# A six-layer Perceiver kernel: tiles normalised inside the running stage instead of in passages between stages

## What was changed

The passages are gone. Each tile is prepared in four steps (r1 to r4), put into successive slots of the running stage: statistics and the reciprocal root of that tile alone, the normalised tile with its two bf16 parts written side by side (`xr`), one DMA that turns it (instead of TensorE), and one DMA that stores it. The DRAM scratch is doubled, so a stage writes one half while the other is read. The next stage's weights are loaded and split, and its first fills done, inside the last slots of the stage before; for that the arena has a new map in which the neighbours' buffers lie apart. To make room, the buffers of turned probabilities (`xpT`, `pT`) shrink from four to two, and `xt` and `xn` from four to two. The self and feed-forward stages are no longer loops but written out; of a cross stage's four heads only the middle two are in a loop. The first stage starts with its first four tiles, and the last stage's weight and row scales are worked out during the stage before.

```diff
-XT = 4
+XT = 2
...
-        scratch = nc.dram_tensor("xn_scratch", (NT, P, 2, KC, P), BF16).ap()
+        scratch = [nc.dram_tensor(f"xn_scratch{i}", (NT, P, 2, KC, P), BF16).ap() for i in range(2)]
...
+        xn = sb("xn", [P, XT, D], F32)
+        xr = sb("xr", [P, XT, 2, D], BF16)
         wstage = sb("wstage", [P, 2, 2048], F32)
...
-        wk = cv([2, KC * P], BF16)
-        wv = cv([2, KC * P], BF16)
-        wo = cv([2, 8 * D], BF16)
...
-        vl = cv([2, 2, GB * P], BF16)
-
...
+        class CrossBufs:
+            pass
+
+        xb = {X0: CrossBufs(), X1: CrossBufs()}
+        for c, early, low, mid, late in ((X0, 0, None, None, None), (X1, 12392, 28776, 55872, 59968)):
+            w, m = xb[c], KC * c.nh * c.hd
...
+                w.xpT = cv([2, c.pairs, 3, P], BF16, 43584)
+            else:
+                w.wq = [Carve(mid)([m], BF16, late), Carve(low)([m], BF16, 34816)]
+                cv = Carve(late)
+                w.wk, w.wv = cv([2, KC * c.hd], BF16), cv([2, KC * c.hd], BF16, 62016)
+                w.q = Carve(34816)([2, 2, GB * c.nh * L], BF16, 43008)
+                w.wo = Carve(43584)([2, c.nh * D], BF16, 51776)
+                cv = Carve(51776)
+                w.v, w.vl = cv([2, 2, GB * c.hd], BF16), cv([2, 2, GB * c.hd], BF16, mid)
+                w.kT = Carve(62016)([2, 2, GB, KEYS], BF16, 65088)
+                w.xpb = Carve(65088)([2, c.pairs, 2 * KEYS], BF16, 69184)
+                cv = Carve(0)
...
+        btop = Carve(62016)([4, D], BF16)
+        w, cv = ab[A0], Carve(43584)
+        w.sw = {n: cv([2, KC, D], BF16, 59968) for n in ("wq", "wk", "wv", "wo")}
+        cv = Carve(0)
...
-        def cross_first(c):
-
-            ahead = [n for u in (2, 3) for n, _ in c.early[u] + c.late[u]]
-            own = [("cin", k, U) for U in (0, 1) for k in range(KC)] + [("xin", 0, 0), ("xin", 0, 1)]
-            own += [("ctx", k, 0) for k in range(KC)] + [("cin", k, 2) for k in range(KC)]
-            own += [("fill", n, 0) for n in range(c.nf)] + [("ctx", k, 1) for k in range(KC)]
-            own += [("scores", 0, 0), ("exp", 0, 0), ("norm", 0, 0)] + [("fill", n, 1) for n in ahead[0:2]]
-            own += [("scores", 1, 0), ("exp", 1, 0), ("top", 0, 0), ("norm", 1, 0)] + [("fill", n, 1) for n in ahead[2:]]
-            own += [("scores", 2, 0), ("exp", 2, 0), ("top", 1, 0), ("norm", 2, 0)]
-            return own + cross_slot(c, 0, 0, False)
...
+        def opening():
+
+            first = each(X0, "load", 0, [0, 1]) + each(X0, "cin", 0) + [rows("rest", 0, 0), rows("bz", 0, 0)]
+            first += [rows("r1", 0, 0), rows("r1", 1, 0)] + each(X0, "w", 0, [0]) + [rows("r2", 0, 0), rows("r2", 1, 0)]
+            first += each(X0, "load", 0, [2]) + [rows("r3", 0, 0), rows("r3", 1, 0), rows("r4", 0, 0), rows("r4", 1, 0)]
+            first += each(X0, "xin", 0, [0]) + each(X0, "w", 0, [1]) + each(X0, "load", 0, [3]) + each(X0, "ctx", 0) + each(X0, "w", 0, [2])
+            first += [rows("r1", 2, 0), rows("r1", 3, 0)] + each(X0, "fill", 0, [0]) + [rows("r2", 2, 0), rows("r2", 3, 0)] + each(X0, "fill", 0, [1])
+            first += [rows("r3", 2, 0), rows("r3", 3, 0), rows("r4", 2, 0), rows("r4", 3, 0)] + each(X0, "xin", 1, [0]) + each(X0, "cin", 1) + each(X0, "cin", 2)
+            first += each(X0, "fill", 0, range(2, X0.nf)) + [rows(f"r{k}", t, 0) for k in (1, 2, 3, 4) for t in (4, 5)] + each(X0, "ctx", 1)
+            slots = [first] + cross_rest(X0) + cross_head(X0, 0, False)
+            for t in range(6, NT):
+                for k in range(4):
+                    slots[2 * t - 11 + k].append(rows(f"r{k + 1}", t, 0))
+            return slots
...
+        def self_stage(slots, c):
+
+            where, s = len(slots), STAGES.index(c) + 1
+            slots += [self_slot(c, U, u) for U in range(NG) for u in range(UNITS)]
+            return [(where + U * UNITS + 2 * n + 1, U * GT + n, s) for U in range(NG) for n in range(GT)]
...
+        def weights_in(slots, c, first, at):
+
+            slots[first] += each(c, "load", 0, [0, 1])
+            for n, where in enumerate(at):
+                slots[where] += each(c, "w", 0, [n])
+                if n + 2 < len(c.chunks):
+                    slots[where] += each(c, "load", 0, [n + 2])
+
+        def lead(slots, end, c, ahead):
+
+            for where, *what in ahead:
+                slots[end + where] += [(c, w, n, U, U % 2, 0, 0) for w, n, U in what]
+
+        def middle():
+
+            slots = []
+            finals = cross_last(slots, X0)
+            if layers > 1:
+                end = len(slots) - 1
+                weights_in(slots, A0, 2, [4, 8, 12, 16, 19, 20, 21, 22])
+                lead(slots, end, A0, [(-8, ("xg", 0, 0)), (-6, ("zero", 0, 0), ("fill", 0, 0)), (-5, ("fill", 1, 0)), (-4, ("xg", 0, 1)),
+                                      (-3, ("fill", 2, 0)), (-1, ("fill", 3, 0))])
+                slots += self_rest(A0, [(4, 0), (5, 0), (0, 1), (1, 1)])
+                at = len(slots)
+                finals += self_stage(slots, A0)
+            if layers > 2:
+                end = len(slots) - 1
+                weights_in(slots, F0, at + 1, [at + 5, at + 9, at + 13, at + 15, at + 16, at + 18, end - 3, end - 1])
+                lead(slots, end, F0, [(-7, ("xg", 0, 0)), (-5, ("fill", 0, 0)), (-4, ("fill", 1, 0)), (-3, ("xg", 0, 1), ("fill", 2, 0)),
+                                      (-2, ("fill", 3, 0)), (-1, ("fill", 4, 0)), (0, ("fill", 5, 0), ("fill", 6, 0), ("fill", 7, 0), ("norms", 0, 0))])
+                at = len(slots)
+                for t in range(NT):
+                    U, n = t // GT, t % GT
+                    slot = each(F0, "fill", U + 1, range(4 * n, 4 * n + 4)) if U + 1 < NG else []
+                    if n == 0 and U + 2 < NG:
+                        slot += each(F0, "xg", U + 2, [0])
+                    if U + 1 == NG and layers > 3:
+                        slot = each(X1, "fill", 0, range(4 * n, 4 * n + 4))
+                    if t > 0 and layers > 3:
+                        slot.append(rows("r1", t - 1, 3))
+                    slots.append(slot + each(F0, "down", U, [n]))
+            if layers > 3:
+                slots += cross_rest(X1)
+                slots[at + NT].insert(0, rows("r1", NT - 1, 3))
+                slots += cross_head(X1, 0, False)
+                for t in range(NT):
+                    for k in (2, 3, 4):
+                        slots[at + t + k - 1].append(rows(f"r{k}", t, 3))
+                weights_in(slots, X1, at + 1, [at + 4, at + 6, at + 8, at + 9])
+                slots[at + 8] += each(X1, "cin", 0)
+                slots[at + 10] += each(X1, "ctx", 0, [0, 1])
+                slots[at + 11] += each(X1, "ctx", 0, [2, 3]) + each(X1, "xin", 0, [0]) + each(X1, "cin", 1)
+                slots[at + 13] += each(X1, "ctx", 1, [0, 1]) + each(X1, "xin", 1, [0])
+                slots[at + 14] += each(X1, "ctx", 1, [2, 3])
+                slots[at + 15] += each(X1, "cin", 2)
+            lay_rows(slots, [r for r in finals if r[2] < layers])
+            return slots
...
+        def program(eng, makers):
+
+            steps = {c: makers[type(c)](T0[c], c) for c in STAGES[:layers]}
+            steps[None], steps[F1] = makers[None], makers[F1]
+
+            def play(slots):
+                for slot in slots:
+                    for c, *what in slot:
+                        steps[c](*what)
+            play(opening())
+            with eng.Fori(1, KV - 1) as h:
+                play(cross_head(X0, h, False))
+            play(middle())
+            if layers > 3:
+                with eng.Fori(1, KV - 1) as h:
+                    play(cross_head(X1, h, False))
+                play(closing())
...
-            def prep(t0, c):
-                nw, sent = len(c.chunks), 2
-                for n in (0, 1):
-                    chunk_in(t0, c, n)
-                split = 0
-                for what, f in prep_order(c):
-                    if what == "w":
-                        split += 1
-                    elif what == "tile":
-
-                        while sent < min(split + 2, nw):
-                            chunk_in(t0, c, sent)
-                            sent += 1
-                        sp.wait_ge(sm["proj_free"], 2 + t0["proj_full"] + f + 1)
...
+            def row_step(what, t, s, *_):
+                T = s * NT + t
+                slot = T % XT
+                if what == "rest":
+                    for n in range(1, NT // PREP_T):
+                        x_in_part(n)
+                elif what == "r3":
+                    sp.wait_ge(sm["xr_lo"], T + 1)
+                    if T >= XT:
+                        sp.wait_ge(xt_out[slot], 16 * (T // XT))
+                    sp.dma_start(xt[:, slot].rearrange("p s k t -> p (s k) t"),
+                                 xr[:, slot].rearrange("p s m -> p (s m)"), transpose=True).then_inc(xt_in[slot], 16)
+                elif what == "r4":
```

(143 more changed lines are left out.)

719 lines of the change are left out of this document (352 added, 367 removed).

## The computation

```python
# x: (32, 64, 512), ctx: (32, 128, 512), float32
x = x + L0_xattn(layernorm(x), ctx)   # 16 heads of 96, 4 key/value heads; keys are context and latents
x = x + L0_attn(layernorm(x))         # 32 heads of 16, causal, with biases
x = x + L0_ffn(layernorm(x))          # relu(x up)^2 down + gated fc1/expert/fc2 path, then a layernorm
x = x + L1_xattn(layernorm(x), ctx)   # 32 heads of 128, 4 key/value heads
x = x + L1_attn(layernorm(x))         # 32 heads of 16, 8 key/value heads, rotary, causal
x = x + L1_ffn(x)                     # rms norm, int8-like activations, ternary weights, gelu
```

## Baseline

| | before |
|---|---|
| median of 3 runs | 3236.44 us |
| profiled execution, its own time | 3230.83 us |
| its span | 3229.0 us |
| PE busy | 2724.3 us (84%) |
| PEld busy | 1948.9 us (60%) |
| DVE busy | 1597.2 us (49%) |
| ACT busy | 1498.8 us (46%) |
| POOL busy | 1403.4 us (43%) |
| PE in 40 slices, tenths | 3999999999578848994899999999999999656654 |
| DVE in 40 slices | 4444444454567762335434444344334444557777 |
| granted PE clock | 9999999999689968996999999999999999778876 |
| chain that ended last | PE 69%; DVE 11%; ACT 6%; issue 5%; POOL 4%; DMA 3% |

### Profiler output for the unedited kernel

The page is one execution under the profiler, slowest core; times in us unless marked ns, Lnnn a source line. Parts: engine busy times, 40 slices in busy tenths (PEclk is TensorE's granted clock), DMA queues, the critical chain, the costliest instruction groups (busy, mean ns, idle before and its releaser), DMA issues.

```text
span 3229.0 us, 70551 instructions
## 1 busy us (share of the span) xinstructions
PE 2724.3 (84%) x27219; PEld 1948.9 (60%) x27378; DVE 1597.2 (49%) x2859; ACT 1498.8 (46%) x3662; POOL 1403.4 (43%) x1311
## 2 busy tenths in 40 slices
PE   3999999999578848994899999999999999656654
PEld 2777777777455526662677667766776677344431
DVE  4444444454567762335434444344334444557777
ACT  2555555554344432222545555455555554324435
POOL 1555555554144422432444444444444444235553
PEclk9999999999689968996999999999999999778876
DMA  5354554442434351003244434443444332423332
GB/s 183 86 125 108 125 113 120 116 110 67 120 68 83 70 151 36 19 33 137 60 100 97 108 80 107 94 109 77 111 92 107 78 87 61 109 47 71 71 66 82
DMA packets 544329, 297.35 MB, mean 92 GB/s; under 512 B 452868, under 2 KB 460932, under 8 KB 544008
## 3 DMA queue, kind: packets, MB, share of 16 engines
q1 hardware_dynamic: 544008, 292.83, 37.5%
HBM read 158.54 MB, written 25.17 MB: 57 GB/s over the span
## 4 chain that ended last, share of the span: by engine, by line
PE 69%; DVE 11%; ACT 6%; issue 5%; POOL 4%; DMA 3%; SPq 0%; DVEq 0%; ACTq 0%; POOLq 0%
PE bank L1352 61%; PE bank L1442 6%; DMA arena<-arena 1%; DVE arena L1206 1%; DVE arena L362 1%; POOL arena L782 1%; PE bank L1368 1%; DVE arena L1201 1%; DVE arena L1196 1%; ACT arena L348 1%; POOL arena L814 1%; DVE arena L1096 1%; DMA xn_scratch<-arena 1%; POOL rstd L773 1%; ACT arena L892 1%
## 5 line engine op out<-in xcount | busy, mean ns | idle before, releaser
L1352 PE MATMUL bank<-arena 128*128 128x512 bf16 (+6 forms) x9266 | 1290.7, 296 | 87.5 <-DVE arena L1211 40.2
L1352 PEld LDWEIGHTS bank<-arena 128*128 128x128 bf16 (+2 forms) x9408 | 760.6, 100 | 564.1 <-issue 112.5
L1352 PE MATMUL bank<-xg,arena 128*128 128x256 bf16 (+1 forms) x7584 | 901.2, 277 | 79.5 <-DMA xg<-xn_scratch 41.8
L1352 PEld LDWEIGHTS bank<-xg,arena 128*128 128x128 bf16 (+1 forms) x7584 | 770.0, 106 | 173.8 <-issue 82.5
L782 POOL TENSOR_TENSOR arena<-arena 128x512 bf16<-128x512 f32 x256 | 302.1, 1182 | 543.3 <-ACT arena L892 543.2
L786 POOL TENSOR_TENSOR arena<-arena 128x384 f32<-128x384 f32 (+1 forms) x256 | 302.0, 1180 | 534.5 <-DVE arena L1123 534.4
L907 ACT ACTIVATE arena<-bank 128x512 bf16<-128x512 f32 (+3 forms) x384 | 211.7, 552 | 549.6 <-PE bank L1352 549.6
L1115 DVE TENSOR_TENSOR arena<-bank,arena 128x512 bf16<-128x512 f32 (+2 forms) x256 | 172.0, 672 | 422.7 <-ACT arena L907 422.7
L915 ACT ACTIVATE arena<-bank,arena 128x192 f32<-128x192 f32 x768 | 313.3, 420 | 46.6 <-DVE arena L1119 44.7
L1442 PE MATMUL bank<-arena 128*96 128x256 bf16 (+1 forms) x1280 | 253.1, 329 | 27.1 <-DMA arena<-arena 22.3
L928 ACT ACTIVATE arena<-bank 96x256 bf16<-96x256 f32 (+1 forms) x256 | 125.5, 490 | 306.3 <-PE bank L1442 302.2
(11 more groups left out here) (138 smaller groups left out, 2648.6 us busy)
## 6 DMA issues: line engine op xcount, KB each, us to landing
arena<-in_ctxT SPq DMA_DIRECT2D x256, 256.0 KB, 3.2
xg<-xn_scratch SPq DMA_DIRECT2D x176, 256.0 KB, 3.4
xn_scratch<-arena SPq DMA_DIRECT2D x80, 256.0 KB, 2.0
wstage<-in_L_xattn_Wq SPq DMA_DIRECT2D x8, 1024.0 KB
wstage<-in_L_xattn_Wo SPq DMA_DIRECT2D x8, 1024.0 KB
arena<-arena SPq DMA_TRANSPOSE x320, 3.7
X<-in_x SPq DMA_DIRECT2D x4, 1024.0 KB, 9.2
out_x<-X SPq DMA_DIRECT2D x16, 256.0 KB, 2.0
```

Of the source, the lines that this page charges most:

```text
L1352: mm = pe.matmul(ps, stat(s), mov(m), start=first and n == 0, stop=last and n == 2, skip_group_check=True)
```

## Measured

New time over old: 0.9656, so faster.

The changed kernel takes 3122.53 us (median of 4 runs, 3119.17 to 3125.90); the kernel before took 3235.68 us beside it. The ratio is 0.9656, 95% interval 0.9644 to 0.9669: 113 us, or 3.4%, faster. The forecast was 3045 us, with 3115 us as its upper end.

What follows compares the result with a forecast made beforehand. TensorE was taken as the bound inside the cross stages, but not between stages. From 3236 us, less 185, 20, 22 and 12, plus 48 for moved work, came 3045 us, range 2995 to 3115, chance 0.94 faster.

Steps and rivals of the forecast that it cites:

- 185 us of removed passages: Four passages between stages, 206 us in all: with weights split and first fills done ahead, about 185 us should go.
- 20 us for overlapping a stage's end with the next one's start: At each passage, overlapping the old stage's drain with the new pipeline's fill should give about 20 us more.
- 22 us at the opening: First fill, at 69 us before: with two tiles instead of sixteen ahead of it, expected some 22 us earlier.
- 12 us at the last stage: Last stage's start, statistics of 16 tiles and the weight scale from 3167 us on, loses about 12 us.
- term of 48 us for work moved into running stages: Running stages: 64 tile preparations, 24 weight splits and possible waits from halved buffers cost 48 us in all.
- the self stage is a chain: Self stages: latency chains, VectorE busy 162 of 220 us and TensorE 186, so moved work costs there; no separate size.
- hidden in the cross stages: Cross stages: most of the moved tile work and weight splits, up to about 2 us per split, hides there.
- The strongest way to the other side: Sync queue: late tile steps delay probabilities some 3 us in 80 or so slots, self stages stretch equally; about 3250 us.

## Looking back

### Why the prediction was wrong, and where it was right

The kernel did get faster, by 113 us (ratio 0.9656, 0.9644 to 0.9669), and for the reason forecast: the passages between stages, in which one stage was over and the next had not begun, are gone. From one stage's last output to the next stage's first took 109.2, 89.7, 122.9 and 114.0 us; now it takes 44.5, 27.0, 49.1 and 54.4 us, 261 us less. The opening gave 29 us and the last stage 7 us. What kept the gain at 113 us is that the running stages took 187 us back, the largest share of it by the tile steps that were put into them, VectorE's part above all: with that part alone left out the kernel took 3058.3 us, 64 us less. The forecast was 3045 us with an upper end of 3115; the time is 3122.5.

1. The gain was sized about right. The prediction summed 185 us of removed passages, 20 us for overlapping a stage's end with the next one's start, 22 us at the opening and 12 us at the last stage, 239 us. Measured were 297 us, of which 37 us were first fills that only changed place (with the fills put back behind the running stage, the stages before them were that much shorter), so 260 us. The opening gave 29 us for a term of 22, though not as forecast: the first fill came at 30.9 us, 38 us earlier, and the next had to wait for the second pair of tiles until 51.4 us. The last stage gave 7 us for a term of 12.

2. The failed step is the term of 48 us for work moved into running stages. Of the 187 us that these stages grew by, 37 are the fills; the other 150 us, three times the term, are the cost. That is the whole miss: 102 us too little cost, less 21 us of gain that was underestimated, against 110 us of gain in the two profiled executions where 191 were forecast. The two errors partly cancel, so the forecast missed by less than its cost term did.

3. The largest share of it is shown: with the tile steps of the four later stages left out, the kernel took 3032.3 us, so they cost 90 us (with them went some 30 us of VectorE's time for statistics that the kernel before already took inside its running stages). It is the engines' part and not the DMAs': with only the turning and storing DMAs left out it took 3121.8 us, no change. VectorE's new part alone (aggregate, epsilon, normalising) is worth 64 us (3058.3 us without it), more than the whole term of 48; GpSimd's is worth 12 us (3110.8 us without it). The other 13 us belong to none of these parts taken singly.

4. The cost is more than the added busy time; what stands behind a moved instruction counts too. The prediction said that the self stage is a chain with VectorE busy most of the time, and there it was right in kind: with VectorE's part left out the first self stage fell from 304.1 to 271.6 us. Those instructions (aggregate, epsilon, normalising) take 17 us of VectorE there, so the stage lost about twice their time. But the prediction does not name the feed-forward stage at all, where VectorE is idle for more than half the time. That stage lost 39 us to the tile steps (288.0 to 249.1 us without them). There ScalarE's copy of the normalised tile was queued ahead of the next projection's ReLU and waited 65.9 us in 15 tiles for VectorE, which came to it only after its own layernorm chain. Leaving out GpSimd's part left this wait at 65.9 us and brought 11 us; leaving out VectorE's part, and the wait with it, brought 28.7 us. In the two tiles with a large weight split in the same queue TensorE idled 5.22 us behind it, and 2.17 us without VectorE's part; in a tile without a split this wait held TensorE by as little as 0.39 us. How much of the 28.7 is the wait and how much VectorE's own 13 us of instructions was not separated. And 10 of the 39 us are not idle time: TensorE was busy 234.3 us at a granted clock of 0.91 with the tile steps and 224.1 us at 0.96 without them, for as many matmuls. The prediction had no term for this; no run kept the waits and restored the clock, so how the two hang together is not shown.

5. The weight splits were in the term of 48 us too, and they are not hidden in the cross stages as the prediction had it. Done twice, the 24 splits (four of them on ScalarE alone) made the stages that hold them 52 us longer, 2.2 us each, which is about VectorE's time for the largest (2.29 us). 21 us of these lie in the last heads of the cross stages, where TensorE is busy 88% and 94% of the time. This is the price of a second set and an estimate for the first; the first was not taken away. Tile steps (up to 90) and splits (up to 52) together come near the 150 us, but this is no clean sum: the first includes statistics that were there before, and the second was measured on copies. The second self stage's 9 us, where aggregate, epsilon and root tile by tile, four scale steps, the last stage's weight work, written-out code and halved buffers are new, were not taken apart.

6. The strongest way to the other side, one sync queue whose tile transfers hold back the probabilities, did not happen. The run without the turning and storing DMAs was as fast as the changed kernel, and TensorE's waits for turned probabilities in the first self stage, 10.9 us before, no longer show among its largest. The first three heads of the second cross stage, with half the buffers, took 915.3 us against 915.5. One place stays open: in the last head of the first cross stage these waits grew from 5.7 to 14.0 us; they were still 10.7 us without the tile transfers and 16.0 us without any tile step, so the tiles do not explain them. No run gave the halved buffers back.

### What to carry to other kernels

Taking a preparation passage away is worth what TensorE idled in it, but its instructions must then be priced by the queue they are put into: for each one, what stands behind it and how long it may wait for its own input. A copy placed ahead of the step that frees a bank can hold that bank while it waits, even on an engine that is idle most of the time. This suggests putting a moved step where its input is long ready, and behind, not ahead of, the step that TensorE needs next; no run here tried it. Overlapping the next stage's first fills was the smaller part here (24 us); the tiles' turning and storing transfers could be moved at no cost.

### What the runs showed of the hardware

VectorE's normalising of a 128x512 tile took 0.46 to 0.55 us in the first self stage and the feed-forward stage, but 2.12, 2.12 and 1.80 us in three cases in the first self stage. Each of these began while GpSimd's multiplication of 128x1024 (L956) ran, 1.83, 1.84 and 1.52 us before its end; in ten others VectorE began 0.16 us before GpSimd and took its usual 0.46 us. One of the long ones, with GpSimd's line behind it:

```profile
1015.66 0.63 DVE L381 TENSOR_TENSOR arena<-wstage,arena 128x512 bf16<-128x512 f32 x1
1016.20 2.12 DVE L1218 TENSOR_SCALAR xn<-X,meanvar,rstd 128x512 f32<-128x512 f32 x1
...
1015.82 2.22 POOL L956 TENSOR_TENSOR arena<-arena 128x1024 f32<-128x1024 f32 x1 [3.55 <-DVE arena L1329]
```

The 128x2048 weight split did the same in that stage, 3.83 us in three cases that began 1.7 us before GpSimd's end, against 2.29 us as a rule elsewhere. By the Trainium skill, SBUF — State Buffer, section "SBUF: two separate sides", VectorE and GpSimd share a pair of ports as an exclusive lock that is held for a whole instruction. The trace agrees: the instruction that begins second gets longer by nearly what is left of the other one (1.66, 1.66 and 1.34 us for the normalisings, 1.54 us for each split), and the one that begins first does not. From the rows it is the smaller part here, 4.7 us for the three normalisings and 4.6 us for the three splits, of the 55 us that the stage grew by.

That 64 turning DMAs of a 128x1024 tile, added to the queue that also turns the probabilities, cost nothing was not expected (3121.8 us without them, 3122.5 with them).
